# A two-layer cross-attention and expert kernel: one exponential per head, both kinds of scores side by side on TensorE, attention outputs scaled on GpSimd, queries and keys projected 256 columns at a time

### Which function is being tuned?

```
qh = _split_heads(q @ wq + bq); kh = _split_heads(k @ wk + bk); vh = _split_heads(v @ wv + bv)
logits = jnp.einsum('bhqd,bhkd->bhqk', qh, kh) * scale + mask * -1000000000.0
attn = jax.nn.softmax(logits, axis=-1)
out = jnp.einsum('bhqk,bhkd->bhqd', attn, vh)
...
x = x + out @ wo + bo
```

### What does the change do?

1. **T and S products are issued in turn** (`score_both`), head by head: T of head 0 (first half), S of head 1, T of head 0 (second half), then T of head 1, S of head 0, T of head 1. Each head's T products wait for their own bank and signal on their own, so `t_done` and `exp_done` count heads.
2. **One exponential per head** (512 elements), two a step, each waiting for its head's T products only. The last batch of a layer keeps one of 1024.
3. **GpSimd multiplies the attention output by the reciprocal sums** in the periods (step 3 of its list in layer 0, step 1 in layer 1); VectorE keeps the reciprocal at step 4 and turns the result back at step 7 in place of 5. The two multiplications at the start of the expert networks stay on VectorE.
4. **Queries are projected in one product of 256 columns** (step 0) and **keys in two** (steps 12 and 14).

```diff
-                for i in parts:
-                    tok = slice(i * P, (i + 1) * P)
-                    e = nc.tensor.matmul(bank[m][:, tok], wnat[:, 0, :], xqT[:, tok], start=True, stop=True)
...
+                nc.tensor.matmul(bank[m][:, 0:SQ], wnat[:, 0, :], xqT[:, :], start=True, stop=True).then_inc(q_projected, 1)
...
+            def transposed(n, step, r, k):
+
+                quad, g, c = step // 4, 2 * (step // 4) + step % 2, step % 4 // 2 * 2
+                m, rows = 2 * t_pair(n, step) + r, slice(HALF * r, HALF * r + STACK)
+                if k == 0:
+                    pe.wait_ge(ld_m[quad // 2], 32 * (n + 1))
+                    bank_free(m)
...
+                if k == 1:
+                    e.then_inc(t_done, 1)
+                    left[m] = exp_done, heads_done(n, step, r)
...
+            def score_both(n, step):
+
+                m = 2 * score_pair(n + 1, step)
+                for r in range(2):
+                    transposed(n, step, r, 0)
+                    if r == 0:
+                        stacks_in(n + 1, step // QT)
+                        bank_free(m)
+                        bank_free(m + 1)
+                        head_scores(bank[m + 1], n + 1, step, 1)
+                    else:
+                        head_scores(bank[m], n + 1, step, 0).then_inc(s_done, 1)
+                    transposed(n, step, r, 1)
+                left[m] = left[m + 1] = max_done, STEPS * (n + 1) + step + 1
...
-                    if 0 <= b < B - 3 and step in (12, 13, 14):
-                        k_project(n + 3, m, step - 11, step - 10)
+                    if 0 <= b < B - 3 and step in (12, 14):
+                        k_project(n + 3, m, step - 12, step - 10)
...
+                    for r in range(2):
+                        act.wait_ge(t_done, heads_done(n, step, r))
+                        nc.scalar.activation(to[:, r, :], bank[m + r], ACT.Exp).then_inc(exp_done, 1)
...
                     if b >= 1 and step == 4:
-                        normalise_output(n - 1)
-                    if b >= 1 and step == 5:
+                        invert_sums(n - 1)
+                    if b >= 1 and step == 7:
                         turn_normalised(n - 1)
...
+            def normalise_output(n):
+                pool.wait_ge(rsum_set, n + 1)
+                pool.wait_ge(o_norm_turned, n)
+                scale_output(nc.gpsimd)
...
+                    if b >= 1 and step == (1 if layer else 3):
+                        normalise_output(n - 1)
```

More of the change, by code:

```diff
@@ L122, in t_pair, with heads_done @@
     return 1 if n % B == B - 1 and step % 2 else TPAIR
+def heads_done(n, step, r=1):
+    return 2 * (STEPS * n + step) + r + 1
 def outputs(half):
@@ L438, in x_turn, with q_project @@
                 left[m] = xq_copied, n + 1
-            def q_project(n, m=M, parts=(0, 1)):
+            def q_project(n, m=M):
                 pe.wait_ge(w_scaled, n // B + 1)
@@ L490, in max_turn @@
                 left[m] = mT_copied, 2 * n + half + 1
-            def score_transposed(n, step):
[L494 to L498, removed]
+            def transposed(n, step, r, k):
[4 more added lines that the diff above has]
+                    bank_free(m)
+                e = nc.tensor.matmul(bank[m][:, k * SQ:(k + 1) * SQ], kstack[n % 3][rows, g, (c + k) * P:(c + k + 1) * P],
+                                     qstack[n % 3][rows, g, :], start=True, stop=True)
+                if k == 1:
+                    e.then_inc(t_done, 1)
+                    left[m] = exp_done, heads_done(n, step, r)
@@ L499, in score_transposed @@
+            def score_transposed(n, step):
                 for k in range(2):
                     for r in range(2):
[L501 to L505, removed]
+                        transposed(n, step, r, k)
@@ L545, in period @@
                 for step in range(STEPS):
-                    if b >= 0:
+                    if b < 0:
+                        score(n + 1, step)
+                    elif b + 1 < B:
+                        score_both(n, step)
+                    else:
                         score_transposed(n, step)
-                    if b + 1 < B:
-                        score(n + 1, step)
                     if n == B and step < LAG:
@@ L559, in period @@
                     if 0 <= b < B - 2:
-                        if step in (0, 1):
-                            q_project(n + 2, M if n == B else m, (step,))
+                        if step == 0:
+                            q_project(n + 2, M if n == B else m)
                         if step in (5, 6, 7, 8):
@@ L597, in period @@
                         y_turn(n - 2, m)
-                    if 0 <= b < B - 3 and step == 11:
-                        k_project(n + 3, m, 0, 1)
             def logits(blk, m, tiles=range(BT)):
@@ L878, in tensor_program, with scale_output @@
             ffn_1()
+        def scale_output(engine):
+            engine.tensor_tensor(o_norm[:, :, :, :].rearrange("p b k v -> p k b v"), o_found[:, :, :, 0:HD],
+                                 rsum[:, :, :].unsqueeze(3).to_broadcast([P, QUADS, BLOCKS, HD]), ALU.mult).then_inc(o_normed, 1)
         def exchange_k(engine, waiting, n):
@@ L2040, in stack_k @@
                     sp.wait_ge(ld_zero, 96)
[L2041 removed]
+                sp.wait_ge(t_done, 2 * STEPS * (n - 2))
                 sp.wait_ge(k_out[n % 2], 48 * (n // 2 + 1))
@@ L2081, in stack_q @@
                 i = n % 3
-                sp.wait_ge(t_done, STEPS * (n - 2))
+                sp.wait_ge(t_done, 2 * STEPS * (n - 2))
                 sp.wait_ge(q_out, 48 * (n + 1))
```

32 lines of the change are left out of this document (16 added, 16 removed).

### What does the profiler show before the change?

How to read it: one execution, slowest core, us unless ns; L and a number is a source line. 1 busy time by engine, 2 the same in 40 slices (tenths; PEclk the granted TensorE clock), 3 DMA queues, 4 the chain that set the end, 5 groups by cost and what they waited for, 6 DMA issues and landing times.

```text
span 702.5 us, 14212 instructions
## 1 busy us (share of the span) xinstructions
PE 655.6 (93%) x5301; PEld 347.0 (49%) x5301; DVE 520.6 (74%) x933; ACT 400.3 (57%) x568; POOL 412.5 (59%) x613
## 2 busy tenths in 40 slices
PE   5989999999989999999999998999999999798897
PEld 3333433443333667666656533434434343465886
DVE  4798999999898784734645578989999898374444
ACT  2067777777778525323232277777777778354342
POOL 4445657766422356879845585687787543456254
PEclk9999999999999999999999999999999999799999
DMA  6735644643400676685943125655563723114311
GB/s 183 204 107 151 155 137 101 177 133 97 108 3 2 149 175 143 159 161 183 205 103 89 48 77 125 178 159 134 152 179 112 184 84 101 32 35 128 110 36 38
DMA packets 66601, 84.97 MB, mean 121 GB/s; under 512 B 7776, under 2 KB 48624, under 8 KB 65024
## 3 DMA queue, kind: packets, MB, share of 16 engines
q1 hardware_dynamic: 63856, 79.44, 43.9%
q0 software_dynamic: 1760, 3.62, 1.6%
q10 hardware_dynamic: 916, 1.00, 0.6%
HBM read 57.57 MB, written 25.80 MB: 119 GB/s over the span
## 4 chain that ended last, share of the span: by engine, by line
PE 75%; ACT 13%; DVE 4%; issue 2%; POOL 2%; DMA 1%; another core or an unknown queue 1%; SPq 0%; ACTq 0%; DVEq 0%; POOLq 0%
PE pair L502 12%; ACT prob L935 11%; PE misc L515 8%; PE outs L629 8%; PE outs L515 7%; PE pair L363 6%; PE pair L463 6%; PE pair L365 6%; PE pair L364 6%; PE misc L416 3%; PE outs L401 2%; DVE negmax L1222 2%; PE outs L727 2%; PE misc L526 1%; PE outs L447 1%
## 5 line engine op out<-in xcount | busy, mean ns | idle before, releaser
L1222 DVE TENSOR_REDUCE negmax<-pair 128x2 f32<-128x1024 f32 x256 | 306.5, 1212 | 37.3 <-PE pair L463 32.6
L935 ACT ACTIVATE prob<-pair 128x1024 f32<-128x1024 f32 x256 | 260.3, 1025 | 92.2 <-PE pair L502 86.1
L502 PE MATMUL pair<-qstack,kstack 54*128 54x256 bf16 x1024 | 100.4, 274 | 20.8 <-ACT prob L935 19.2
L463 PE MATMUL pair<-kstack,qstack 51*128 51x512 bf16 (+1 forms) x512 | 98.1, 379 | 1.7 <-issue 0.9
L1456 DVE TENSOR_TENSOR hid<-pair,silu 128x512 f32<-128x512 f32 x68 | 46.7, 688 | 69.5 <-PE pair L365 50.7
L502 PEld LDWEIGHTS pair<-qstack,kstack 54*128 54x128 bf16 x1024 | 30.0, 94 | 125.9 <-ACT prob L935 100.6
L1082 ACT ACTIVATE silu<-pair 128x512 f32<-128x512 f32 x68 | 40.6, 599 | 87.8 <-PE pair L365 84.0
L515 PE MATMUL misc<-prob,vaug 128*32 128x256 f32 x1024 | 81.9, 395 | 3.0 <-ACT prob L935 2.8
L515 PE MATMUL outs<-prob,vaug 128*32 128x256 f32 x1024 | 83.4, 390 | 0.0
L629 PE MATMUL outs<-hid,down 128*128 128x512 f32 x136 | 70.0, 596 | 0.7 <-POOL hid L1888 0.5
L363 PE MATMUL pair<-xT,eh 128*128 128x512 f32 x136 | 70.3, 517 | 0.0
(11 more groups left out here) (290 smaller groups left out, 1093.3 us busy)
## 6 DMA issues: line engine op xcount, KB each, us to landing
kstack<-k_terms SPq DMA_DIRECT2D x30, 384.0 KB
w_here<-w_rows SPq DMA_DIRECT2D x32, 256.0 KB, 4.9
w_there<-w_rows SPq DMA_DIRECT2D x32, 256.0 KB, 5.3
k_terms<-kparts SPq DMA_DIRECT2D x16, 384.0 KB, 2.6
qstack<-q_terms SPq DMA_DIRECT2D x30, 192.0 KB, 3.6
ctx_nat<-in_ctxT SPq DMA_DIRECT2D x16, 256.0 KB, 3.3
k_terms<-kparts SPq DMA_DIRECT2D x16, 256.0 KB, 2.9
w_nat<-in_L_gu SPq DMA_DIRECT2D x9, 352.0 KB, 4.0
```

The costliest lines, as they stand in the source:

```text
L463: return nc.tensor.matmul(to, qstack[n % 3][rows, g, qt * P:(qt + 1) * P], kstack[n % 3][rows, g, :], start=True, stop=True)
L502: e = nc.tensor.matmul(bank[m + r][:, k * SQ:(k + 1) * SQ], kstack[n % 3][rows, g, (c + k) * P:(c + k + 1) * P], qstack[n % 3][rows, g, :] ...
L935: nc.scalar.activation(prob[:, quad % 2, 2 * g:2 * g + 2, c:c + 2, :].rearrange("p j c q -> p j (c q)"), pair[t_pair(n, step)][:, :, :], A ...
L1222: nc.vector.tensor_reduce(negmax[:, n % 2, 2 * g:2 * g + 2, qt], pair[score_pair(n, step)][:, :, :], AX.X, ALU.max, negate=True).then_inc( ...
```

### How long did it take before?

| | |
|---|---|
| Timed runs | median 708.71 us of 3 (703.84 to 710.87) |
| Profiled execution, first to last instruction | 702.5 us |
| Busy in it: PE, DVE, POOL, ACT | 655.6, 520.6, 412.5, 400.3 us |
| Mean granted TensorE clock | 0.993 |

### What was predicted before the run?

TensorE and the loop through the exponentials both bound steps near 1.5 us. Layer 0 -7.3 and layer 1 -2.7 make -10.0 us, from 708.71 to 698.7 (forecast 692 to 703); range 687 to 709.

### Faster or slower?

Run time went down by 0.72%.

Median of 20 runs: 703.91 us (696.68 to 709.02), beside 705.92 us for the kernel before. The ratio is 0.9928, interval 0.9904 to 0.9953: 0.7% faster, half of the 1.4% forecast. The median lies inside the range of 687 to 709, but above the 692 to 703 of the forecast itself, where the prediction had put B and D. The forecast of 698.7 started from a median of three runs, 708.71, which stands 2.8 above that of 20. The runs of the changed kernel fall into two groups: eleven have a mean granted clock of 0.985 or less and a median of 706.28 us, nine a higher one and 698.11 us. Of 62 runs of the kernel before, made beside the experiments, eight have such a clock.

What follows compares the result with a forecast made beforehand.

Steps and rivals of the forecast that it cites:

- B: Rival, no change: the two exponentials don't overlap, or each semaphore wait costs more than 0.06; 705 us, chance 0.15.
- D: Rival, about the same: GpSimd's product comes later than step 7 in both layers and VectorE stands; 704 us, chance 0.05.
- Loop, exponentials and block: Attention steps: loop's wait goes at steps 2, 4, 10 (-0.99 a period), head 1 waits +0.86, exponentials 0.49 apart, block near 0.54.
- Rival A: Slower: halves of TensorE's array don't run unequal products at once, each step's block takes 0.64; 721 us, chance 0.13.
- a predicted 7.3: Layer 0 gain in us: -2.8 over periods 1 to 4, about -1.5 each in periods 0, 5 and 6.
- backlog of VectorE at steps 10 to 14: Possible unseen stall where VectorE turns outputs and takes statistics while steps get shorter; no size given.
- it is not the bound: VectorE, busy 22.64 of 24.79 us a period: losing 0.62 us of multiplication there gains nothing by itself.
- Calls: Larger projections on TensorE: 0.63 each in place of two of 0.42; queries -0.21 a period, keys -0.42.
- Scaling on GpSimd: Multiplication moved from VectorE: 0.73 to 1.28 us on GpSimd, 0.73 taken, with no wait at step 7.
- so I take that delay as hidden behind the keys' transfer: Layer 1: queries' parts come 0.73 later at no cost; uncovered, the delay costs 0.5 a period.
- period 14 loads no stacks, -1.4: Last period of layer 1: gains 1.4 us, since it loads no stacks by DMA.
- C: Rival, much faster: layer 1 gains as layer 0, the DMA chain moving along with TensorE; 694 or 690 us, chance 0.12.

Runs made afterwards that it cites:

- the experiment with narrow ones: Changed kernel with queries and keys projected 128 columns at a time, at the steps of the kernel before: 699.78 us, ratio 0.9903.
- the queries' write first: Changed kernel with SyncE issuing the write of the queries' parts ahead of the keys' read in layer 1: 696.91 us, ratio 0.9878.
- the second profile: The changed kernel profiled once more, with no edit: 693.17 us, one run.
- both edits: Changed kernel with the queries' write ahead of the keys' read in layer 1 and the scaling back on VectorE: 695.64 us, ratio 0.9856.
- paused kernel: Changed kernel with a wait on GpSimd's split of the keys ahead of step 1 in periods 2 to 5: 724.28 us, ratio 1.0250.
- filled wait: Changed kernel with ten idle products on TensorE ahead of S at step 0 of period 14: 698.95 us, ratio 0.9861.

### Why was the prediction half right?

**Loop, exponentials and block: right.** Block 0.54, exponentials 0.49 apart, head 1 waiting 0.25 behind a bare step (step 14: 1.11 + 0.63 + 0.24 = 1.98, 155.27 to 157.25) and 0.12 behind one of 1.24 (step 12: 1.86, 152.29 to 154.15). TensorE's wait for exponentials at T fell from 19.2 us in all to 0.8; what is left of it lies inside the blocks. Rival A (unequal products take turns) and B (exponentials don't overlap) are excluded by these rows. The Trainium skill, TensorEngine Tiling (Array Packing), Tiling Modes, has tiles operate independently; the trace agrees for products of 256 and 512 columns, with the block of 0.54.

**Layer 0: two terms were put at nothing.** It gained 6.3 for a predicted 7.3.

The first is step 3. A full period was to gain 0.68 and gained 0.51 to 0.52 (periods 2 to 4). The prediction saw no change at step 3, where `y_turn` had been free under the loop's wait; with that wait gone the step takes 0.36 more (1.51 to 1.87). Of this 0.23 is head 1's wait, where 1.36 less the 1.35 of step 2 leaves 0.01: ScalarE copies the projected queries (0.48, at 137.60), and the exponentials of step 2 start 0.65 behind its T (137.31 to 137.96) in place of 0.44. In period 1, which has no `y_turn`, step 3 takes 1.34 and the period gained 0.99. Cover that a change removes has to be asked of every call that used it. Small gains at steps 7 and 15 (0.07 and 0.12) and no cost of alternating (0.08 taken) make up for part.

The second is larger. Periods 5 and 6 were to gain 1.5 each and gained 1.03 and 1.22: their steps 13 and 14, 1.51 before, take 1.72 each. At step 13 of periods 5, 6 and 13 S waits 0.33 for VectorE; in period 5:

```profile
178.41 0.39 PE L464 MATMUL pair<-kstack,qstack 51*128 51x512 bf16 x1 [0.33 <-DVE negmax L1252]
```

This is the backlog of VectorE at steps 10 to 14 that the prediction named as a stall it couldn't see. So VectorE does bound there, against "it is not the bound" in the prediction. At step 14 it is `y_turn` again (0.37), in the open like that of step 3.

**Calls: right.** 0.63 each, and the experiment with narrow ones shows the net of 0.16 a period.

**Scaling on GpSimd: cheap and hidden, as predicted.** It lasts 627 ns on average there, under the lower bound of 0.73, against 622 on VectorE and 426 for the two products left on VectorE. The rule of a factor of two (the Trainium skill, GPSIMD Engine Reference, section 4.1) does not hold for it: even by the 426 the factor is 1.5. It was never late for step 7, so D fell. The step "so I take that delay as hidden behind the keys' transfer" held in the order of the changed kernel, where the write's landing follows the keys' read. With the queries' write first the cover is gone, and the write is issued 0.5 a period later, the price that the prediction gave for an uncovered delay.

**Layer 1: the step that failed is its end.** The prediction tied half of layer 1 to fixed DMA work and gave -2.7; the profile has +2.89 and the second one -2.75. That the second agrees is luck: period 8, put at none, gained 1.1 in both, and periods 9 to 13, put at -1.75, gained 1.9 in one and 0.7 in the other. What failed is "period 14 loads no stacks, -1.4". Period 14 loads none, yet its step 0 computes S of the last batch from stacks that came in period 13, which the change had shortened to 23.69 against a chain of over 24; it took 5.93 more than before. The wait lands on an engine that then loses its clock, in a part of the executions: 31.10 against 24.29 in the second profile, 4.2 more than the 2.6 by which the wait was longer, and of this price the prediction knew nothing. In the profiled execution most of the missing gain is here; with the order that brings the stacks nearly in time, 9.6 us are there. Layer 1 is then 4.2 shorter than before, and 5.6 with both edits (170.27), towards what C had for it. That the median came to lie inside the range is luck too: B and D, which set its upper end, have other mechanisms, and the rows exclude both.

**What stays open.** The last stretch took 119.7 to 125.5 us in these profiles with almost the same code, and its clock doesn't explain it: 120.2 (paused kernel) and 125.5 (filled wait) both have 0.96. Why its waits differ between executions was not tried. Why the clock falls behind one wait and not behind another of the same length is open. Nor is it shown, in runs that have no profile, that period 14 is where the clock fell.

### What carries over to other kernels?

When a change shortens a loop that also gives a DMA chain its time, lay the chain's length beside the new period before counting the gain, and look first at the order in which one queue issues it. Price the wait by what the engine loses behind it, too. And when a wait goes, ask of each call in its shadow what it will cost in the open.

### What had not been expected of the hardware

After 2.70 us (period 14) and after 3.5 to 3.6 us (the pauses) without work TensorE went on at a granted clock of 0.50, for about 10 us and for 3 to 7. After 1.46 us (period 10) it stayed at 1.00; after 1.05 us it fell in one kernel, and after 1.04 us it stayed in another. A write of 64 to 192 KB landed 5.4 us after its issue behind a read queued 1 us earlier, and 2 us after it ahead of that read.
